# Graph attention with residual and layer norm: three DVE compares per unit, a step buffer between compare and mask, and sums taken by reductions

## The chip, the cores and the metric

The program runs on one core of a Trainium2 chip. The metric is device time of one execution in microseconds. Three timed runs of the kernel before gave 3049.79, 3051.3 and 3052.25 us, median 3051.3.

The engines are called as the profile calls them: PE (TensorE), DVE (VectorE), ACT (ScalarE), POOL (GpSimd) and SP (SyncE, here a queue of DMA issues only).

## The reference

For each of 8 batches of 2048 nodes with 512 features, 8 attention heads of width 64 are computed over a 0/1 adjacency matrix, the heads are concatenated, added to x, and normalised:

```python
h = jnp.einsum('bnf,hfo->bhno', x, W)
s1 = jnp.einsum('bhno,ho->bhn', h, a1)
s2 = jnp.einsum('bhno,ho->bhn', h, a2)
e = leaky_relu(s1[..., :, None] + s2[..., None, :], negative_slope=0.2)
attn = softmax(where(adj > 0, e, -9e15), axis=-1)
h_prime = jnp.einsum('bhnm,bhmo->bhno', attn, h)
x = layernorm(x + heads_concatenated(h_prime))
```

## The kernel before

The exponential of a leaky ReLU of a sum is a product of one factor of the row and one of the column, with one pair of factors where s1 + s2 is positive and another where it is not. So no 2048x2048 exponential is taken. For every head the kernel makes two 0/1 masks: `m_pos` (edge, and sum positive) and `m_neg` (edge, and sum not positive). PE multiplies `m_pos` by `b_both` and `m_neg` by `d_both`, which hold h times the column factor, split in a high and a low half of 16 bits, and a denominator column: 2 x 65 = 130 columns. The row factor `r_row` scales the negative part.

**Tiling.** One unit is one head of one block of 512 rows: 4 row tiles, 16 column chunks of 128. There are 32 units in a batch (4 blocks of 8 heads) and 256 in all. Ahead of the units of a batch stands a split stage of 16 chunks (PE line 473, DVE `split_chunk`, POOL lines 1014 and 1016), which makes `b_both` and `d_both`.

**One unit, in steps.** ACT (`compare`, line 574) writes 14 of the 16 chunks of the step function of s1 + s2 straight into `m_pos`; DVE (`compare`, line 793) writes the other 2, one in each half ("quad") of the unit. DVE then ANDs each half in place with the mask of edges (`make_pos`, line 807) and XORs the whole into `m_neg` (`make_neg`, line 814). PE runs 64 matmuls on `m_pos` (line 499) and 64 on `m_neg` (line 529). DVE copies the positive sums out of PSUM (`take_pos`, line 634), adds the negative sums times `r_row` by four instructions (`take_neg`, line 644), adds high and low halves (line 650) and takes a reciprocal (line 652). POOL divides (lines 970 and 975).

**Order.** Each engine has its own hand-written order, and semaphores join them. In its iteration for unit u DVE does: compare(u+1), the two halves of make_pos(u+1), take_pos(u), make_neg(u+1), in half of the iterations a maximum over x (line 625), take_neg(u), and in three iterations of each block after the first a piece of the layer norm (lines 657 to 674). In the last unit of a batch DVE first makes the scores of the next batch (line 747), on which ACT's compare waits. ACT does compare(u+1) in iteration u, with pieces of the adjacency matrix (line 540) and of x (line 546) between. `m_pos` and `m_neg` have two buffers; compare(u) waits until `m_neg` of unit u-2 is made and the positive sums of unit u-2 are done.

Of the kernel before, what the change touches and what calls it, by code (L numbers as in the profile page):

```python
# [20 lines left out]
P = 128  # L21
# [19 lines left out]
BLK = 512  # L41
QUADS = 2
DVE_SLOTS = {0: (7,), 1: (7,)}

# [16 lines left out]
def gat_kernel(nc, x, adj, W, a1, a2, out):  # L61
# [28 lines left out]
    with ExitStack() as ctx:  # L90
        def sb(name, shape, dt):
            return ctx.enter_context(nc.sbuf_tensor(name, shape, dt))
# [3 lines left out]
        def sem(name, free=None):  # L96

            s = ctx.enter_context(nc.semaphore(name))  # L100
            start[s] = 0 if free is None else free + 1
            return s
# [20 lines left out]
        maskT = [sb(f"maskT{i}", [P, JC // 2, 2 * BLK], FP8) for i in range(2)]  # L123

        m_pos = [sb(f"m_pos{i}", [P, JC // 2, 2 * BLK], FP8) for i in range(2)]
        m_neg = [sb(f"m_neg{i}", [P, JC // 2, 2 * BLK], FP8) for i in range(2)]
        s1_bc = [sb(f"s1_bc{i}", [P, BLK], F32) for i in range(2)]
        adj_in = [sb(f"adj_in{i}", [P, JH * P], I32) for i in range(2)]
# [39 lines left out]
        tiny = sb("tiny", [P, H, O1], BF16)  # L168
        both = sb("both", [P, IT, 2, O1], F32)
        total = [sb(f"total{i}", [P, IT, O1], F32) for i in range(2)]  # L170
# [67 lines left out]
        pos_made = sem("pos_made", free=QUADS)  # L238
        neg_made = sem("neg_made", free=1)
        pos_read = sem("pos_read", free=0)  # L240
        neg_read = sem("neg_read", free=0)
        unit_done = sem("unit_done", free=1)
        pos_summed = sem("pos_summed", free=1)
        total_made = sem("total_made", free=0)
        den_inverted = sem("den_inverted")
# [21 lines left out]
        def slot(bank, it):  # L267
            return ps[:, bank + it // 2, it % 2 * S:(it % 2 + 1) * S]


        both_of_banks = both[:].rearrange("p (k t) l c -> p k (t l c)", t=2)

# [261 lines left out]
        def _(act):  # L534
# [27 lines left out]
            def compare(u, h):  # L562
                act.wait_ge(s1_spread, u + 1)
                act.sem_inc(waited[act.engine], 1)

                act.wait_ge(neg_made, at(neg_made, u - 1))
                act.sem_inc(waited[act.engine], 1)
                act.wait_ge(pos_summed, at(pos_summed, u - 1))
                act.sem_inc(waited[act.engine], 1)
                for qd in range(QUADS):  # L570
                    for c in range(JQ):
                        if c not in DVE_SLOTS.get(qd, ()):
                            j = qd * JQ + c
                            ins = nc.scalar.activation(chunk(m_pos[h % 2], j, 0, BLK), ps[:, BANK_S1 + h % 2, :], ACT.Relu,  # L574
                                                       bias=s2_steep[:, j, h:h + 1], scale=STEEP, saturate=False)
                    ins.then_inc(step_act, 1)
# [43 lines left out]
        def _(dve):  # L620
# [6 lines left out]

            def take_pos(u):

                dve.wait_ge(total_made, at(total_made, u))  # L630
                dve.sem_inc(waited[dve.engine], 1)
                dve.wait_ge(pos_summed, at(pos_summed, u + 1))
                dve.sem_inc(waited[dve.engine], 1)
                V.tensor_copy(both_of_banks, ps[:, 0:2, 0:2 * S]).then_inc(pos_read, 1)  # L634

            def take_neg(u, h, it0):
                hp = h % 2
                dve.wait_ge(pos_read, at(pos_read, u + 1))
                dve.sem_inc(waited[dve.engine], 1)
                dve.wait_ge(unit_done, at(unit_done, u + 1))  # L640
                dve.sem_inc(waited[dve.engine], 1)
                for it in range(IT):
                    sums = both[:, it, :, :].rearrange("p l c -> p (l c)")
                    ins = V.scalar_tensor_tensor(out=sums, in0=slot(2, it), scalar=r_row[:, it0 + it, h:h + 1], in1=sums,  # L644
                                                 op0=ALU.mult, op1=ALU.add)
                    if it == IT - 1:
                        ins.then_inc(neg_read, 1)
                dve.wait_ge(neg_read, at(neg_read, u + 1))
                dve.wait_ge(att_made, at(att_made, u - 1))
                V.tensor_tensor(total[hp][:], both[:, :, 0, :], both[:, :, 1, :], ALU.add).then_inc(total_made, 1)  # L650
                dve.wait_ge(total_made, at(total_made, u + 1))
                V.reciprocal(den_inv[hp][:], total[hp][:, :, O]).then_inc(den_inverted, 1)  # L652
# [127 lines left out]

            def compare(u, h, nth):
                hp = h % 2

                dve.wait_ge(neg_made, at(neg_made, u - 1))
                dve.sem_inc(waited[dve.engine], 1)
                dve.wait_ge(pos_summed, at(pos_summed, u - 1))
                dve.sem_inc(waited[dve.engine], 1)
                dve.wait_ge(s1_loaded[hp], 16 * (nth + 1))
                dve.sem_inc(waited[dve.engine], 1)
                for qd, chunks in DVE_SLOTS.items():  # L790
                    for c in chunks:
                        j = qd * JQ + c
                        ins = V.tensor_scalar(chunk(m_pos[hp], j, 0, BLK).bitcast(FP8_WIDE), s1_bc[hp][:], s2_neg[:, j, h:h + 1],  # L793
                                              STEP_UP, ALU.is_gt, ALU.mult, saturate=False)
                ins.then_inc(step_dve, 1)

            def make_pos(u, h, mask, qd, first_of_block=None):
                hp = h % 2
                if qd == 0:
                    if first_of_block is not None:  # L800
                        for slot in range(2):
                            dve.wait_ge(piece_turned[slot], at(piece_turned[slot], 16 * IT * (first_of_block + 1)))
                            dve.sem_inc(waited[dve.engine], 1)
                    dve.wait_ge(step_dve, at(step_dve, u + 1))
                dve.wait_ge(step_act, at(step_act, QUADS * u + qd + 1))
                js = slice(qd * JQ // 2, (qd + 1) * JQ // 2)
                V.tensor_tensor(words(m_pos[hp][:, js, :]), words(m_pos[hp][:, js, :]),  # L807
                                words(mask[:, js, :]), ALU.bitwise_and).then_inc(pos_made, 1)
# [7 lines left out]

            def make_masks(u, h, mask, nth, first_of_block=None, with_pos=False):
                compare(u, h, nth)
                for qd in range(QUADS):
                    make_pos(u, h, mask, qd, first_of_block)  # L820
                if with_pos:

                    take_pos(u - 1)
                make_neg(u, h, mask)
# [6 lines left out]
            V.nop().then_inc(neg_read, start[neg_read])  # L831
            V.nop().then_inc(total_made, start[total_made])
            V.memset(ones_bf[:], 1.0).then_inc(ones_bf_made, 1)
# [44 lines left out]
            with nc.Fori(0, B, engines=[dve.engine], hint_back_edge=True) as b:  # L878
                batch_start(b)
                for jc in range(JC):  # L880
                    split_chunk(b, jc)
                    if jc == 1:
                        compare(b * UNITS + 1, 1, b * (UNITS // 2))
                    if jc in (4, 6):
                        make_pos(b * UNITS + 1, 1, maskT[0], jc // 2 - 2)
                    if jc == 9:
                        make_neg(b * UNITS + 1, 1, maskT[0])
                    for when, work in ((11, ln_first_half), (12, ln_statistics), (14, ln_apply)):
                        if jc == when:
                            with dve.If(b > 0):  # L890
                                work(KB * b - 1, 1)
                for k in range(KB):
                    g = b * KB + k
                    for h in range(H):
                        unit = k * H + h
                        u = g * H + h
                        if unit == UNITS - 1:
                            turn_s2(b + 1)
                            dve.sem_inc(waited[dve.engine], 1)
                            with dve.If(b < B - 1):  # L900
                                make_masks(u + 1, 0, maskT[0], (g + 1) * (H // 2), g + 1)
                            take_pos(u)
                        elif h == H - 1:
                            make_masks(u + 1, 0, maskT[(k + 1) % 2], (g + 1) * (H // 2), g + 1, with_pos=True)
                        elif unit > 0:
                            make_masks(u + 1, h + 1, maskT[k % 2], g * (H // 2) + (h + 1) // 2, with_pos=True)
                        else:
                            take_pos(u)
                        if unit in TILE_UNIT:
# [156 lines left out]
```

## Time and profile before

| | |
|---|---|
| median of 3 timed runs | 3051.3 us |
| profiled execution, its own time | 3049.79 us |
| its span in the profile | 3048.1 us |
| PE busy | 2650.5 us (87%) |
| DVE busy | 2729.3 us (90%) |
| ACT busy | 2417.2 us (79%) |
| POOL busy | 841.0 us (28%) |
| granted TensorE clock, mean | 0.969 of full speed |

Busy time is the union of an engine's instructions. Instructions of one engine overlap in the record: each starts before the one ahead of it has ended. What an instruction costs its engine in a row of others is therefore the distance from one start to the next, which is shorter than its duration.

### The profile page before, as it was taken

Reading aid. Unit: us, or ns where it says so; the run is one execution under the profiler, and the core shown is the slowest. Engines: PE = TensorE matmul, PEld = TensorE weight load, DVE = VectorE, ACT = ScalarE, POOL = GpSimd, SP = SyncE. Lnnn points to the kernel's source line nnn. Section 1 sums busy time; section 2 is a strip of 40 time slices with the busy share of each in tenths; the row PEclk is TensorE's granted clock in tenths of the full one; section 3 lists DMA queues with packets and bytes.
Section 4 is the critical chain, followed back from the end, with each engine's and each line's share of the span. In section 5 each row is a group of like instructions: output and inputs, shape, how many; then the busy total and the mean of one; then the engine's idle time right before and its main releaser. Section 6 shows DMA issues by size and latency. Waiting matters only on the chain.

```text
span 3048.1 us, 94883 instructions
## 1 busy us (share of the span) xinstructions
PE 2650.5 (87%) x36162; PEld 2275.6 (75%) x36162; DVE 2729.3 (90%) x4505; ACT 2417.2 (79%) x4038; POOL 841.0 (28%) x1011
## 2 busy tenths in 40 slices
PE   4898889989898898988989889898888988889885
PEld 2498875888668885788848888488874988758885
DVE  4899988999889998899988999889998999889996
ACT  2399973999649995599937998389973999739994
POOL 3522116121252213322143221512215121162211
PEclk9999999999999999999999999999999999999998
DMA  6346633575435654267542665337644476345763
GB/s 167 87 104 163 160 103 97 127 168 141 116 83 131 163 137 136 56 155 165 131 111 68 161 163 127 97 84 166 160 112 112 100 160 159 103 105 120 165 144 89
DMA packets 281095, 388.25 MB, mean 127 GB/s; under 512 B 161856, under 2 KB 161856, under 8 KB 280672
## 3 DMA queue, kind: packets, MB, share of 16 engines
q1 hardware_dynamic: 253536, 315.24, 39.3%
q0 software_dynamic: 27136, 67.12, 12.8%
q8 instruction: 296, 4.85, 0.6%
q14 instruction: 127, 1.04, 0.1%
HBM read 313.52 MB, written 34.14 MB: 114 GB/s over the span
## 4 chain that ended last, share of the span: by engine, by line
DVE 40%; issue 25%; PE 23%; ACT 6%; DVEq 2%; POOL 0%; DMA 0%; ACTq 0%; POOLq 0%
DVE m_pos L807 8%; PE ps L473 8%; PE ps L499 7%; DVE both L644 7%; PE ps L529 6%; ACT m_pos L574 6%; DVE m_pos L793 5%; DVE both L634 3%; DVE total L650 3%; DVE m_neg L814 2%; DVE xmax L625 2%; DVE y L674 2%; DVE prod L776 1%; DVE prod_d L779 1%; PE ps L410 1%
## 5 line engine op out<-in xcount | busy, mean ns | idle before, releaser
L574 ACT ACTIVATE m_pos<-ps,s_steep 128x512 fp8e4<-128x512 f32 x3584 | 2179.6, 1081 | 419.9 <-PE ps L424 309.6
L499 PE MATMUL ps<-b_both,m_pos 128*128 128x130 f16 x16384 | 1030.2, 223 | 242.0 <-DVE both L634 220.4
L499 PEld LDWEIGHTS ps<-b_both,m_pos 128*128 128x128 fp8e5 x16384 | 978.6, 99 | 275.0 <-issue 273.8
L529 PE MATMUL ps<-d_both,m_neg 128*128 128x130 f16 x16384 | 989.8, 222 | 46.5 <-DVE both L644 46.1
L529 PEld LDWEIGHTS ps<-d_both,m_neg 128*128 128x128 fp8e5 x16384 | 966.5, 99 | 74.2 <-issue 64.1
L807 DVE TENSOR_TENSOR m_pos<-m_pos,maskT 128x1024 uint32<-128x1024 uint32 x512 | 616.5, 1242 | 78.0 <-ACT m_pos L574 44.0
L814 DVE TENSOR_TENSOR m_neg<-m_pos,maskT 128x2048 uint32<-128x2048 uint32 x256 | 583.9, 2281 | 0.4
L473 PE MATMUL ps<-W_sb,xT 128*128 128x512 f32 x1024 | 462.1, 613 | 39.6 <-DVE prod_d L779 39.6
L540 ACT ACTIVATE adj_cut<-adj_in 128x1024 fp8e4<-128x1024 int32 x264 | 363.7, 1429 | 130.1 <-DMA adj_in<-in_adj 130.1
L970 POOL TENSOR_TENSOR den_scaled<-den_inv,bound 128x4 f32<-128x4 f32 x256 | 62.2, 243 | 1456.7 <-DVE den_inv L652 1396.1
L473 PEld LDWEIGHTS ps<-W_sb,xT 128*128 128x128 f32 x1024 | 200.4, 197 | 295.7 <-issue 240.5
L793 DVE TENSOR_SCALAR m_pos<-s_bc,s_neg 128x512 fp8e5<-128x512 f32 x512 | 288.5, 607 | 52.2 <-issue 32.9
L644 DVE SCALAR_TENSOR_TENSOR both<-ps,r_row,both 128x130 f32<-128x130 f32 x1024 | 288.9, 343 | 30.6 <-PE ps L529 26.0
L975 POOL TENSOR_TENSOR y<-total,den_scaled 128x256 f32<-128x256 f32 x256 | 239.9, 937 | 22.5 <-POOL den_scaled L970 2.3
L634 DVE COPY both<-ps 128x520 f32<-128x520 f32 x256 | 177.1, 692 | 37.2 <-PE ps L499 36.4
L501 PE MATMUL ps<-tiny,ones_bf 128*128 128x65 bf16 x1024 | 200.4, 196 | 0.0
L1016 POOL TENSOR_TENSOR d_both<-prod_d,d_both 128x512 f16<-128x512 f32 x128 | 177.2, 1384 | 9.1
L1014 POOL TENSOR_TENSOR b_both<-prod,b_both 128x512 f16<-128x512 f32 x128 | 143.8, 1124 | 108.1 <-DVE prod L776 105.9
L546 ACT ACTIVATE xT<-ps 128x512 f32<-128x512 f32 x144 | 149.2, 1036 | 14.1 <-PE ps L391 14.1
L948 POOL DMA_DIRECT2D x_sum<-in_x x128 | 117.7, 920 | 130.7 <-DMA x_sum<-in_x 130.0
L391 PE MATMUL ps<-ident,x_in 128*128 128x128 f32 x576 | 94.1, 289 | 39.8 <-DMA x_in<-in_x 39.8
L625 DVE TENSOR_REDUCE xmax<-x_in 128x1 f32<-128x512 f32 x144 | 97.7, 678 | 26.0 <-DMA x_in<-in_x 26.0
(89 smaller groups left out, 1396.1 us busy)
## 6 DMA issues: line engine op xcount, KB each, us to landing
adj_in<-in_adj SPq DMA_DIRECT2D x266, 512.0 KB, 5.0
s_bc<-s_rows SPq DMA_DIRECT2D x258, 256.0 KB, 3.8
x_in<-in_x SPq DMA_DIRECT2D x144, 256.0 KB, 5.2
x_sum<-in_x POOLq DMA_DIRECT2D x128, 256.0 KB, 5.9
y<-in_x POOLq DMA_DIRECT2D x32, 1024.0 KB, 9.8
out<-y SPq DMA_DIRECT2D x32, 1024.0 KB, 7.3
maskT<-adj_cut SPq DMA_TRANSPOSE x264, 4.2
W_sb<-in_L_gnn_W SPq DMA_DIRECT2D x4, 256.0 KB, 7.2
```

The costliest lines, as they stand in the source:

```text
L473: mm = pe.matmul(ps[:, H_BANKS[jc % 3], :], xT[:, fc, jc * P:(jc + 1) * P], W_sb[:, fc, :], start=(fc == 0), stop=(fc == FC - 1))
L499: mm = pe.matmul(acc, mask, b_both[:, j, h, :, :], start=(j == 0), stop=(j == JC - 1))
L501: pe.matmul(acc[:, 0:O1], ones_bf[:], tiny[:, h, :], start=False, stop=False)
L529: mm = pe.matmul(acc, mask, d_both[:, j, h, :, :], start=(j == 0), stop=(j == JC - 1))
L540: nc.scalar.activation(adj_cut8[slot][:], adj_in[slot][:], ACT.Relu, scale=STEEP, saturate=False).then_inc(adj_cut, 1)
L574: ins = nc.scalar.activation(chunk(m_pos[h % 2], j, 0, BLK), ps[:, BANK_S1 + h % 2, :], ACT.Relu, bias=s2_steep[:, j, h:h + 1], scale=STEE ...
L634: V.tensor_copy(both_of_banks, ps[:, 0:2, 0:2 * S]).then_inc(pos_read, 1)
L644: ins = V.scalar_tensor_tensor(out=sums, in0=slot(2, it), scalar=r_row[:, it0 + it, h:h + 1], in1=sums, op0=ALU.mult, op1=ALU.add)
L793: ins = V.tensor_scalar(chunk(m_pos[hp], j, 0, BLK).bitcast(FP8_WIDE), s1_bc[hp][:], s2_neg[:, j, h:h + 1], STEP_UP, ALU.is_gt, ALU.mult, ...
L807: V.tensor_tensor(words(m_pos[hp][:, js, :]), words(m_pos[hp][:, js, :]), words(mask[:, js, :]), ALU.bitwise_and).then_inc(pos_made, 1)
L814: V.tensor_tensor(words(m_neg[hp][:]), words(m_pos[hp][:]), words(mask[:]), ALU.bitwise_xor).then_inc(neg_made, 1)
L975: G.tensor_tensor(y[par][:, :, h * O:(h + 1) * O], total[hp][:, :, 0:O], den_scaled[hp][:].unsqueeze(2).to_broadcast([P, IT, O]), ALU.mult ...
```

## The change

`DVE_SLOTS` gives DVE chunks 6 and 7 of the first half and chunk 7 of the second, so that DVE makes three compares per unit and ACT 13. Both write into a new tile `step`, one buffer per half, and `make_pos` reads `step` and writes `m_pos`. ACT's compare(u) of a half now waits until `make_pos` of that half of unit u-1 is done; its two old waits are gone, and DVE's compare loses the same two. `make_pos` takes over the wait for the positive sums of unit u-2. `take_pos` is now a reduction over the pair (high, low) straight out of PSUM into `total`, `take_neg` a reduction of the same form into `neg_part`, a product with `r_row`, and a sum.

```diff
-DVE_SLOTS = {0: (7,), 1: (7,)}
+DVE_SLOTS = {0: (6, 7), 1: (7,)}
+        step = [sb(f"step{i}", [P, JQ // 2, 2 * BLK], FP8) for i in range(QUADS)]
-        both = sb("both", [P, IT, 2, O1], F32)
+        neg_part = sb("neg_part", [P, IT, O1], F32)
+        def slots(bank):
+            return ps[:, bank:bank + 2, 0:2 * S].rearrange("p k (t l c) -> p k t c l", t=2, l=2)
             def compare(u, h):                                   # ACT
                 act.wait_ge(s1_spread, u + 1)
-                act.wait_ge(neg_made, at(neg_made, u - 1))
-                act.wait_ge(pos_summed, at(pos_summed, u - 1))
                 for qd in range(QUADS):
+                    act.wait_ge(pos_made, at(pos_made, QUADS * (u - 1) + qd + 1))
...
-            def take_pos(u):
-                dve.wait_ge(total_made, at(total_made, u))
-                dve.wait_ge(pos_summed, at(pos_summed, u + 1))
-                V.tensor_copy(both_of_banks, ps[:, 0:2, 0:2 * S]).then_inc(pos_read, 1)
+            def take_pos(u, h):
+                dve.wait_ge(pos_summed, at(pos_summed, u + 1))
+                dve.wait_ge(att_made, at(att_made, u - 1))
+                V.tensor_reduce(total[hp][:], slots(0), AX.X, ALU.add).then_inc(pos_read, 1)
...
-                for it in range(IT):
-                    sums = both[:, it, :, :].rearrange("p l c -> p (l c)")
-                    ins = V.scalar_tensor_tensor(out=sums, in0=slot(2, it), scalar=r_row[:, it0 + it, h:h + 1], in1=sums,
-                                                 op0=ALU.mult, op1=ALU.add)
-                V.tensor_tensor(total[hp][:], both[:, :, 0, :], both[:, :, 1, :], ALU.add).then_inc(total_made, 1)
+                r = r_row[:, it0:it0 + IT, h:h + 1].to_broadcast([P, IT, O1])
+                V.tensor_reduce(neg_part[:], slots(2), AX.X, ALU.add).then_inc(neg_read, 1)
+                V.tensor_tensor(neg_part[:], neg_part[:], r, ALU.mult).then_inc(neg_scaled, 1)
+                V.tensor_tensor(total[hp][:], total[hp][:], neg_part[:], ALU.add).then_inc(total_made, 1)
...
-            def compare(u, h, nth):                              # DVE
+            def compare(h, nth):
-                dve.wait_ge(neg_made, at(neg_made, u - 1))
-                dve.wait_ge(pos_summed, at(pos_summed, u - 1))
                 dve.wait_ge(s1_loaded[hp], 16 * (nth + 1))
-                        ins = V.tensor_scalar(chunk(m_pos[hp], j, 0, BLK).bitcast(FP8_WIDE), s1_bc[hp][:], s2_neg[:, j, h:h + 1],
+                        ins = V.tensor_scalar(chunk(step[qd], c, 0, BLK).bitcast(FP8_WIDE), s1_bc[hp][:], s2_neg[:, j, h:h + 1],
...
+                    dve.wait_ge(pos_summed, at(pos_summed, u - 1))          # make_pos
-                V.tensor_tensor(words(m_pos[hp][:, js, :]), words(m_pos[hp][:, js, :]),
+                V.tensor_tensor(words(m_pos[hp][:, js, :]), words(step[qd][:]),
```

What stands in a row on DVE in one iteration of the units, before (from the copy of the positive sums to the masks of the next unit):

```order
L634 COPY both<-ps 128x520 [waits total_made,pos_summed]
L813 ISA [waits unit_done]
L814 TENSOR_TENSOR m_neg<-m_pos,maskT 128x2048 [waits pos_made]
L624 ISA
L625 TENSOR_REDUCE xmax<-x_in 128x1 [waits x_loaded0]
L644 SCALAR_TENSOR_TENSOR both<-ps,r_row,both 128x130 [waits pos_read,unit_done]
L644 SCALAR_TENSOR_TENSOR both<-ps,r_row,both 128x130 x3
L650 TENSOR_TENSOR total<-both 128x260 [waits att_made,neg_read]
L652 RECIPROCAL den_inv<-total 128x4 [waits total_made]
L793 TENSOR_SCALAR m_pos<-s_bc,s_neg 128x512 [waits neg_made,pos_summed,s1_loaded1]
L793 TENSOR_SCALAR m_pos<-s_bc,s_neg 128x512
```

and the same place on DVE after:

```order
L632 TENSOR_REDUCE total<-ps 128x260 [waits pos_summed,att_made]
L801 ISA [waits unit_done]
L802 TENSOR_TENSOR m_neg<-m_pos,maskT 128x2048 [waits pos_made]
L623 ISA
L624 TENSOR_REDUCE xmax<-x_in 128x1 [waits x_loaded0]
L638 TENSOR_REDUCE neg_part<-ps 128x260 [waits unit_done]
L640 TENSOR_TENSOR neg_part<-neg_part,r_row 128x260 [waits neg_read]
L642 TENSOR_TENSOR total<-total,neg_part 128x260 [waits neg_scaled]
L644 RECIPROCAL den_inv<-total 128x4 [waits total_made]
L780 TENSOR_SCALAR step<-s_bc,s_neg 128x512 [waits s1_loaded1]
L780 TENSOR_SCALAR step<-s_bc,s_neg 128x512 x2
```

The copy and the four fused instructions have become two reductions and a product, there is a third compare, and the first compare has one wait where it had three.

On ACT, one compare of a unit before:

```order
L563 REGISTER_ALU
L574 ACTIVATE m_pos<-ps,s_steep 128x512 [waits s1_spread,neg_made,pos_summed]
L574 ACTIVATE m_pos<-ps,s_steep 128x512 x13
```

and after:

```order
L565 REGISTER_ALU
L568 ISA [waits s1_spread]
L573 ACTIVATE step<-ps,s_steep 128x512 [waits pos_made]
L573 ACTIVATE step<-ps,s_steep 128x512 x5
L568 REGISTER_ALU
L573 ACTIVATE step<-ps,s_steep 128x512 [waits pos_made]
L573 ACTIVATE step<-ps,s_steep 128x512 x6
```

One run of 14 has become runs of 6 and 7, each behind a wait for DVE's mask of the same half of the unit before.

## Rows read from the trace of the kernel before

**Rows 1.** The page: busy us (share of the span) x instructions.
```profile
PE 2650.5 (87%) x36162; PEld 2275.6 (75%) x36162; DVE 2729.3 (90%) x4505; ACT 2417.2 (79%) x4038; POOL 841.0 (28%) x1011
```

**Rows 2.** Busy time by stage: the units of one batch; the split stage of the next.
```profile
core 0: us, PE busy (x) PEld busy (x) DVE busy (x) ACT busy (x) POOL busy (x), PEclk, DMA share, GB/s
884.60:1176.00 291.40, 259.16 (x4246) 246.91 (x4244) 274.61 (x452) 275.18 (x465) 57.55 (x85) 0.98 0.55 131
...
1190.00:1244.00 54.00, 49.31 (x112) 21.47 (x110) 49.83 (x86) 10.37 (x14) 41.16 (x35) 0.94 0.43 110
```

**Rows 3.** Waits: who for whom, us in all, times, longest.
```profile
PE ps L499 <- DVE both L634: 220.4, 198, 3.3
...
DVE m_pos L807 <- ACT m_pos L574: 44.0, 16, 3.0
...
DVE both L644 <- PE ps L529: 26.0, 17, 3.8
```

**Rows 4.** Timeline of DVE, one iteration: start, duration, what, idle before.
```profile
1000.49 0.18 DVE L652 RECIPROCAL den_inv<-total 128x4 f32<-128x4 f32 x1
1000.93 1.24 DVE L793 TENSOR_SCALAR m_pos<-s_bc,s_neg 128x512 fp8e5<-128x512 f32 x2 [0.26 <-issue]
1002.30 2.36 DVE L807 TENSOR_TENSOR m_pos<-m_pos,maskT 128x1024 uint32<-128x1024 uint32 x2
1004.57 0.69 DVE L634 COPY both<-ps 128x520 f32<-128x520 f32 x1
1005.18 2.28 DVE L814 TENSOR_TENSOR m_neg<-m_pos,maskT 128x2048 uint32<-128x2048 uint32 x1
...
1007.98 1.13 DVE L644 SCALAR_TENSOR_TENSOR both<-ps,r_row,both 128x130 f32<-128x130 f32 x4
1009.14 0.43 DVE L650 TENSOR_TENSOR total<-both 128x260 f32<-128x260 f32 x1
1009.60 0.18 DVE L652 RECIPROCAL den_inv<-total 128x4 f32<-128x4 f32 x1
```

**Rows 5.** Timeline of POOL, the same place, then one without a compare beside.
```profile
1000.76 0.19 POOL L970 TENSOR_TENSOR den_scaled<-den_inv,bound 128x4 f32<-128x4 f32 x1 [6.89 <-DVE den_inv L652]
1001.03 0.86 POOL L975 TENSOR_TENSOR y<-total,den_scaled 128x256 f32<-128x256 f32 x1
...
970.45 0.61 POOL L975 TENSOR_TENSOR y<-total,den_scaled 128x256 f32<-128x256 f32 x1
```

**Rows 6.** Timeline of DVE: compares behind the layer norm, and with POOL idle.
```profile
970.00 1.29 DVE L657 BATCH_NORM_STATS2 ln_stats<-y 128x6 f32<-128x512 f32 x2
971.21 0.87 DVE L793 TENSOR_SCALAR m_pos<-s_bc,s_neg 128x512 fp8e5<-128x512 f32 x2
...
1162.18 0.88 DVE L793 TENSOR_SCALAR m_pos<-s_bc,s_neg 128x512 fp8e5<-128x512 f32 x2 [0.18 <-issue]
```

**Rows 7.** Single lines of DVE: duration ns min/median/max.
```profile
L793 DVE TENSOR_SCALAR m_pos<-s_bc,s_neg x512: 467/490/1371, 82.3 to 3007.0; 128x512 fp8e5<-128x512 f32 x171
...
L625 DVE TENSOR_REDUCE xmax<-x_in x144: 671/678/686, 6.2 to 2936.2; 128x1 f32<-128x512 f32 x144
...
L692 DVE TENSOR_REDUCE stat<-s_col x9: 367/370/374, 68.8 to 2993.5; 128x8 f32<-128x128 f32 x9
...
L866 DVE TENSOR_REDUCE w_norm<-ps x1: 692/692/692, 62.5 to 62.5; 128x1 f32<-128x512 f32 x1
```

**Rows 8.** Timeline of ACT around the same iteration.
```profile
992.23 8.28 ACT L574 ACTIVATE m_pos<-ps,s_steep 128x512 fp8e4<-128x512 f32 x14
1000.23 1.22 ACT L540 ACTIVATE adj_cut<-adj_in 128x1024 fp8e4<-128x1024 int32 x1
1001.17 0.76 ACT L546 ACTIVATE xT<-ps 128x512 f32<-128x512 f32 x1
1001.65 8.39 ACT L574 ACTIVATE m_pos<-ps,s_steep 128x512 fp8e4<-128x512 f32 x14
```

**Rows 9.** Timeline of DVE at the end of a batch: the masks of the next one's first unit.
```profile
1176.34 0.89 DVE L793 TENSOR_SCALAR m_pos<-s_bc,s_neg 128x512 fp8e5<-128x512 f32 x2 [0.73 <-DVE s_neg L747]
1180.25 1.22 DVE L807 TENSOR_TENSOR m_pos<-m_pos,maskT 128x1024 uint32<-128x1024 uint32 x1 [3.03 <-ACT m_pos L574]
1184.30 1.22 DVE L807 TENSOR_TENSOR m_pos<-m_pos,maskT 128x1024 uint32<-128x1024 uint32 x1 [2.83 <-ACT m_pos L574]
```

**Rows 10.** Timeline of PE: two row tiles of the positive part.
```profile
997.33 1.07 PE L499 MATMUL ps<-b_both,m_pos 128*128 128x130 f16 x16
...
998.26 1.07 PE L499 MATMUL ps<-b_both,m_pos 128*128 128x130 f16 x16
```

More of the change, by code:

```diff
@@ L238, in gat_kernel @@
         pos_made = sem("pos_made", free=QUADS)
-        neg_made = sem("neg_made", free=1)
+        neg_made = sem("neg_made", free=0)
         pos_read = sem("pos_read", free=0)
@@ L243, in gat_kernel @@
         pos_summed = sem("pos_summed", free=1)
-        total_made = sem("total_made", free=0)
+        neg_scaled = sem("neg_scaled")
+        total_made = sem("total_made")
         den_inverted = sem("den_inverted")
@@ L268, in slot @@
             return ps[:, bank + it // 2, it % 2 * S:(it % 2 + 1) * S]
-        both_of_banks = both[:].rearrange("p (k t) l c -> p k (t l c)", t=2)
+        def slots(bank):
+            return ps[:, bank:bank + 2, 0:2 * S].rearrange("p k (t l c) -> p k t c l", t=2, l=2)
         def chunk(tile, j, i0, n):
@@ L564, in compare @@
                 act.sem_inc(waited[act.engine], 1)
-                act.wait_ge(neg_made, at(neg_made, u - 1))
-                act.sem_inc(waited[act.engine], 1)
-                act.wait_ge(pos_summed, at(pos_summed, u - 1))
-                act.sem_inc(waited[act.engine], 1)
                 for qd in range(QUADS):
+                    act.wait_ge(pos_made, at(pos_made, QUADS * (u - 1) + qd + 1))
+                    act.sem_inc(waited[act.engine], 1)
                     for c in range(JQ):
@@ L573, in compare @@
                             j = qd * JQ + c
-                            ins = nc.scalar.activation(chunk(m_pos[h % 2], j, 0, BLK), ps[:, BANK_S1 + h % 2, :], ACT.Relu,
+                            ins = nc.scalar.activation(chunk(step[qd], c, 0, BLK), ps[:, BANK_S1 + h % 2, :], ACT.Relu,
                                                        bias=s2_steep[:, j, h:h + 1], scale=STEEP, saturate=False)
@@ L626, in max_x @@
                                 apply_absolute_value=True).then_inc(x_maxed, 1)
-            def take_pos(u):
-                dve.wait_ge(total_made, at(total_made, u))
+            def take_pos(u, h):
+                hp = h % 2
+                dve.wait_ge(pos_summed, at(pos_summed, u + 1))
+                dve.wait_ge(att_made, at(att_made, u - 1))
                 dve.sem_inc(waited[dve.engine], 1)
-                dve.wait_ge(pos_summed, at(pos_summed, u + 1))
-                dve.sem_inc(waited[dve.engine], 1)
-                V.tensor_copy(both_of_banks, ps[:, 0:2, 0:2 * S]).then_inc(pos_read, 1)
+                V.tensor_reduce(total[hp][:], slots(0), AX.X, ALU.add).then_inc(pos_read, 1)
             def take_neg(u, h, it0):
                 hp = h % 2
-                dve.wait_ge(pos_read, at(pos_read, u + 1))
-                dve.sem_inc(waited[dve.engine], 1)
+                r = r_row[:, it0:it0 + IT, h:h + 1].to_broadcast([P, IT, O1])
                 dve.wait_ge(unit_done, at(unit_done, u + 1))
-                dve.sem_inc(waited[dve.engine], 1)
-                for it in range(IT):
-                    sums = both[:, it, :, :].rearrange("p l c -> p (l c)")
-                    ins = V.scalar_tensor_tensor(out=sums, in0=slot(2, it), scalar=r_row[:, it0 + it, h:h + 1], in1=sums,
-                                                 op0=ALU.mult, op1=ALU.add)
-                    if it == IT - 1:
-                        ins.then_inc(neg_read, 1)
+                V.tensor_reduce(neg_part[:], slots(2), AX.X, ALU.add).then_inc(neg_read, 1)
                 dve.wait_ge(neg_read, at(neg_read, u + 1))
-                dve.wait_ge(att_made, at(att_made, u - 1))
-                V.tensor_tensor(total[hp][:], both[:, :, 0, :], both[:, :, 1, :], ALU.add).then_inc(total_made, 1)
-                dve.wait_ge(total_made, at(total_made, u + 1))
+                V.tensor_tensor(neg_part[:], neg_part[:], r, ALU.mult).then_inc(neg_scaled, 1)
+                dve.wait_ge(neg_scaled, u + 1)
+                V.tensor_tensor(total[hp][:], total[hp][:], neg_part[:], ALU.add).then_inc(total_made, 1)
+                dve.wait_ge(total_made, u + 1)
                 V.reciprocal(den_inv[hp][:], total[hp][:, :, O]).then_inc(den_inverted, 1)
@@ L779, in split_chunk @@
                 V.tensor_tensor(full_d, bank, kd, ALU.mult).then_inc(hi_d_made, 1)
-            def compare(u, h, nth):
+            def compare(h, nth):
                 hp = h % 2
-                dve.wait_ge(neg_made, at(neg_made, u - 1))
-                dve.sem_inc(waited[dve.engine], 1)
-                dve.wait_ge(pos_summed, at(pos_summed, u - 1))
-                dve.sem_inc(waited[dve.engine], 1)
                 dve.wait_ge(s1_loaded[hp], 16 * (nth + 1))
@@ L815, in make_neg, with make_masks @@
                                 ).then_inc(neg_made, 1)
-            def make_masks(u, h, mask, nth, first_of_block=None, with_pos=False):
-                compare(u, h, nth)
+            def make_masks(u, h, mask, nth, first_of_block=None, before=None):
+                compare(h, nth)
                 for qd in range(QUADS):
                     make_pos(u, h, mask, qd, first_of_block)
-                if with_pos:
-                    take_pos(u - 1)
+                if before is not None:
+                    take_pos(u - 1, before)
                 make_neg(u, h, mask)
@@ L831, in _ @@
             V.nop().then_inc(neg_read, start[neg_read])
-            V.nop().then_inc(total_made, start[total_made])
             V.memset(ones_bf[:], 1.0).then_inc(ones_bf_made, 1)
@@ L882, in _ @@
                     if jc == 1:
-                        compare(b * UNITS + 1, 1, b * (UNITS // 2))
+                        compare(1, b * (UNITS // 2))
                     if jc in (4, 6):
@@ L901, in _ @@
                                 make_masks(u + 1, 0, maskT[0], (g + 1) * (H // 2), g + 1)
-                            take_pos(u)
+                            take_pos(u, h)
                         elif h == H - 1:
-                            make_masks(u + 1, 0, maskT[(k + 1) % 2], (g + 1) * (H // 2), g + 1, with_pos=True)
+                            make_masks(u + 1, 0, maskT[(k + 1) % 2], (g + 1) * (H // 2), g + 1, before=h)
                         elif unit > 0:
-                            make_masks(u + 1, h + 1, maskT[k % 2], g * (H // 2) + (h + 1) // 2, with_pos=True)
+                            make_masks(u + 1, h + 1, maskT[k % 2], g * (H // 2) + (h + 1) // 2, before=h)
                         else:
-                            take_pos(u)
+                            take_pos(u, h)
                         if unit in TILE_UNIT:
```

## The prediction

> **What bounds the kernel now.** The page comes first: DVE and ACT are both close to full [rows 1]. By stage, the two stand almost level in the units of a batch, some 275 us of 291.4 each, while in the split stage PE and DVE are busy and ACT is not [rows 2]. Level shares do not say who leads, so I go to the waits. PE's positive matmuls waited for DVE's take_pos 198 times, nearly once a unit, and DVE waited for ACT's compares only 16 times in 256 units [rows 3]. Those 16 are two per batch, at its end [rows 9]. Between them DVE runs on: the iteration from 1000.49 to 1009.60 is 9.11 us long, and its only idle time of note is 0.26 us ahead of the compares [rows 4]. ACT's compares for the masks at 1002.30 and 1003.44 were the 14 of 992.23, over at 1000.51 [rows 8]; the second half stood ready 2.9 us before DVE came to it. ACT too has no gap, yet it runs ahead: DVE is the chain in the units, and what it gains or loses in an iteration the program gains or loses. There are 30 such iterations per batch (units 1 to 30) and 8 batches.
>
> **The third compare.** A single compare takes 0.490 us [rows 7], two of them 0.87 to 0.89 [rows 6, 9], so one more is 0.40 us from start to start. With POOL's division beside them two take 1.24 us [rows 4]. POOL shows the other side: its product takes 0.61 us alone and 0.86 beside a compare [rows 5]. It is held until the first compare is through, some 0.3 us into it, then runs 0.61 to 1001.89, and the second compare ends 0.28 after it, at 1002.17. They exclude each other. The mask follows at 1002.30, 0.13 later.
>
> Now the same with three, counted from the end of the reciprocal (1000.67). Two of the three waits in front of the compares are gone. They were taken in turn by DVE's queue; I give them 0.11 us each, so the gap of 0.26 shrinks to 0.04 (bounds: nothing saved, all 0.26 saved). POOL is ready at 0.36, as now. Either it goes after compare one (0.37 to 0.98), compare two ends at 1.26, compare three at 1.66, and the mask starts at 1.79; or it goes after compare two (0.77 to 1.38), compare three ends at 1.66, and the mask starts at 1.79 again. Now it starts at 1.63, or at 1.55 where the gap is 0.18, 1.59 in the mean: **+0.20 us**. I count 19 such iterations in a batch (compares of units 2 to 10, 14 to 18, 22 to 26).
> Five have the gap and no division beside (units 12, 20, 28, 30, 31, as at 1162.18 [rows 6]): 0.40 - 0.22 = **+0.18**.
> Six stand behind a piece of the layer norm without a gap (units 11, 13, 19, 21, 27, 29, as at 971.21 [rows 6]): **+0.40**.
> Sum per batch: 19 x 0.20 + 5 x 0.18 + 6 x 0.40 = 7.1 us.
>
> **The sums.** take_pos now costs 0.61 us (1004.57 to 1005.18 [rows 4]). The reduction reads the same 520 elements. A reduction of 512 out of PSUM took 0.692 us and one out of SBUF 0.678 [rows 7], the copy of 520 took 0.69 [rows 4]: so I price it like the copy, no change. take_neg now takes from 1007.98 to 1009.78, 1.80 us. After: reduction 0.69, product 0.43, sum 0.43 (both like line 650), reciprocal 0.18 and three hand-overs of 0.03 (as between line 650's end at 1009.57 and 1009.60): 1.82, **+0.02**. But the new reductions read pairs 65 words apart. The trace has no such read of PSUM. Its one reduction with spread inputs, out of SBUF, took 0.370 us for 128 elements [rows 7] where 128/512 of the 0.533 us that elements take, plus the fixed 0.145, would be 0.278: 0.092 more, or 0.72 ns per element. On 520 that is 0.37 us per reduction, 0.75 per unit. Lower end nothing, upper end 0.75. I take nothing: PSUM serves PE 16 x 130 + 65 columns in 0.93 us [rows 10], 2.3 words per ns, where DVE asks for about one, so even a memory that hands over a pair of words at a time and wastes one of them keeps up. The wait for the negative sums, now 0.44 us sooner out of PSUM, frees PE, which is not late there.
>
> **What does not count.** ACT's 13th compare less frees (1000.23 - 992.23)/14 = 0.57 us [rows 8], off the chain, except at the end of a batch: there DVE stands idle 3.03 and 2.83 us for ACT [rows 9], ACT having started on new scores, and the third compare fits in that idle time. 14 become 13: **-0.57** per batch. The two old waits of ACT never ended last, so taking them away gives nothing. In the split stage PE is the bound [rows 2], and DVE's extra compare lies beside it; without that cover it is 0.4 per batch. Where DVE waits for PE's negative sums (17 times, 26.0 us [rows 3]) a later DVE waits less: -0.4 per batch. The wait for pos_summed moved into make_pos is long over, and it is taken during the compares.
>
> **The new wait of ACT.** Compare(u) may start when the first mask of u-1 is done: 1.22 us after that mask's start plus 0.08. Thirteen run 12 x 0.57 and a last one of about 0.85: over 9.0 us after that mask's start. DVE wants them for its second mask, one iteration plus 1.14 later, 10.25 in the iteration of rows 4 and 9.65 in one without line 625's 0.60. Slack of 0.6 us or more: no cost. Behind the wait stand only ACT's own compares and the pieces of lines 540 and 546, of which a unit's worth fits, 0.94 and 0.48 us [rows 8].
>
> **The sum.** Per batch 7.1 + 30 x 0.02 - 0.57 - 0.4 = 6.7 us, times 8: +54 us on the profiled execution's 3049.8, which is 3104; that execution is 1.5 below the median, so I say **3105 us**. Its own range, by the bounds of gap and hand-overs: 3080 to 3135.
>
> **Rivals.**
> *Spread reads cost (0.25).* Each reduction takes 0.37 us more, as line 692 did [rows 7]. For it: the only reduction with a stride in the trace. Against it: that was SBUF, and PE's rate [rows 10]. Price: 0.75 x 30 x 8 = 180, time 3285; a third of the penalty gives 3165.
> The Trainium skill (Advanced Engine Details and Errata, PSUM Cachelines) says that PSUM has lines of 8 bytes and that every two consecutive elements should lie together; by it each read here would open a new line, which speaks for this rival. No row of this case shows it for PSUM.
>
> *The compares get in before POOL (0.07), the other sign.* With the gap gone compare one starts at 0.04 and all three run 0.40 apart before POOL's product gets its turn, which then runs beside the mask. Mask at 0.04 + 0.8 + 0.49 + 0.13 = 1.46 instead of 1.59, so 19 x -0.13 + 0.9 + 2.4 + 0.6 - 0.97 = 0.5 per batch, and with the whole gap saved 19 x 0.04 and 5 x 0.04 less, -0.5: 3046 to 3055, and if POOL's start slips behind the masks as well, to 3040. It decides from the point at which POOL's product, ready at 0.36, starts after the third compare. Against it: in rows 4 and 5 POOL got in between two compares that stood 0.40 apart.
> The Trainium skill (SBUF — State Buffer, SBUF: two separate sides) calls the port pair that DVE and GpSimd share an exclusive lock, held for the whole instruction by whichever starts first; by that rule the trace agrees with the order that I took.
>
> *ACT's new wait bites (0.05).* If the hand-over is slower by 0.5 us than 0.08, the short iterations are paced by it: up to 0.5 x 30 x 8 = 120 more, 3225. Then DVE's second mask waits for ACT hundreds of times.
>
> *ACT was the pacer (0.05).* It is as full as DVE in the units, and 0.57 less per unit would let DVE close its idle time (291.4 - 274.6 = 16.8 us per batch [rows 2], of which 5.9 at the end [rows 9]). With DVE's own additions of 7.7 against at most 10.9 it would be -3 per batch, 3025. Against it: ACT's lead of 2.9 us.
>
> **How the numbers follow.** Forecast 0.58, rivals 0.25, 0.07, 0.05, 0.05. The range for 8 in 10 runs from 3070, just under the forecast's own, to 3285, the price of the first rival. About 0.2% (6 us) is what can be told from no change. Faster: the pacer and part of the port rival, 0.07. Same: the rest of it and a forecast too dear by 50, 0.05. Slower: 0.88.
>
> **What would show it.** Two reductions of 0.69 us each; if they show about 1.06 the first rival holds. Three compares over about 1.6 us with POOL's product inside. DVE's busy share over 91% with PE waiting longer for take_pos (line 632 after). ACT idle inside the units, some 0.5 to 1 us in each, ended by DVE's mask. DVE's waits for ACT still 16 and about 8 us shorter in all (0.57 + 0.40 eight times). A shorter span, or a DVE that waits for ACT in most units, would prove me wrong.

## The result, and the profile after

| | before | after |
|---|---|---|
| median of timed runs, us | 3051.1 | 3096.8 (3095.6 to 3099.3) |
| ratio to before | | 1.0152 (1.014 to 1.0165) |
| profiled execution, its span | 3048.1 | 3095.8 |

The change made the kernel 46 us slower. 3105 had been forecast, with 3080 to 3135 for that case.

The page after, answering to [rows 1] (busy us, share, instructions):

```profile
PE 2660.4 (86%) x36162; PEld 2283.5 (74%) x36162; DVE 2825.2 (91%) x4249; ACT 2283.5 (74%) x3782; POOL 822.4 (27%) x1011
```

DVE is 96 us busier and ACT 134 us less busy. The waits after (who for whom, us in all, times, longest), answering to [rows 3]:

```profile
PE ps L501 <- DVE total L632: 271.1, 194, 3.5
...
ACT step L573 <- DVE m_pos L795: 204.3, 160, 2.4
...
DVE m_pos L795 <- ACT step L573: 36.7, 15, 2.8
...
DVE neg_part L638 <- PE ps L531: 20.5, 9, 2.6
```

PE waits 51 us longer for take_pos. ACT now waits for DVE's masks 160 times, 1.3 us each in the mean. DVE still waits for ACT only at the ends of batches, 7 us less in all: DVE is the chain, as before, and it has become longer. One iteration on DVE (start, duration, what), answering to [rows 4]:

```profile
1016.29 0.18 DVE L644 RECIPROCAL den_inv<-total 128x4 f32<-128x4 f32 x1
1016.51 1.67 DVE L780 TENSOR_SCALAR step<-s_bc,s_neg 128x512 fp8e5<-128x512 f32 x3
1018.31 2.36 DVE L795 TENSOR_TENSOR m_pos<-step,maskT 128x1024 uint32<-128x1024 uint32 x2
1020.59 0.69 DVE L632 TENSOR_REDUCE total<-ps 128x260 f32<-128x520 f32 x1
1021.20 2.28 DVE L802 TENSOR_TENSOR m_neg<-m_pos,maskT 128x2048 uint32<-128x2048 uint32 x1
1023.39 0.68 DVE L624 TENSOR_REDUCE xmax<-x_in 128x1 f32<-128x512 f32 x1
1023.99 0.69 DVE L638 TENSOR_REDUCE neg_part<-ps 128x260 f32<-128x520 f32 x1
1024.71 0.43 DVE L640 TENSOR_TENSOR neg_part<-neg_part,r_row 128x260 f32<-128x260 f32 x1
1025.17 0.43 DVE L642 TENSOR_TENSOR total<-total,neg_part 128x260 f32<-128x260 f32 x1
1025.64 0.18 DVE L644 RECIPROCAL den_inv<-total 128x4 f32<-128x4 f32 x1
```

The bracket with idle time ahead of the compares is gone. The compares take 1.67 us where two took 1.24. Reciprocal to reciprocal is 9.35 us against 9.11. POOL at the same two places, answering to [rows 5]:

```profile
1016.56 0.19 POOL L957 TENSOR_TENSOR den_scaled<-den_inv,bound 128x4 f32<-128x4 f32 x1 [8.03 <-DVE den_inv L644]
1016.83 0.67 POOL L962 TENSOR_TENSOR y<-total,den_scaled 128x256 f32<-128x256 f32 x1
1025.90 0.41 POOL L957 TENSOR_TENSOR den_scaled<-den_inv,bound 128x4 f32<-128x4 f32 x1 [8.39 <-DVE den_inv L644]
1026.39 0.73 POOL L962 TENSOR_TENSOR y<-total,den_scaled 128x256 f32<-128x256 f32 x1
```

Both orders that the prediction listed occur. At 1016.83 the product comes in behind the first compare and ends at 1017.50. At 1026.39 it comes in behind two and ends at 1027.12, the small product ahead of it having been held to 0.41 us. The mask follows 1.84 us after the end of the reciprocal in the one case, and 1.71 us (from 1025.82 to 1027.53) in the other.

By distances between starts, read event by event and averaged over 8 batches, in us per iteration:

| | compares beside POOL's product (152) | gap, no product (40) | behind the layer norm (48) |
|---|---|---|---|
| reciprocal's end to first compare | 0.244 to 0.007 | 1.391 to 1.171 | 1.620 to 1.594 |
| first compare to first mask | 1.389 to 1.784 | 1.010 to 1.417 | 1.026 to 1.450 |
| first mask to second | 1.154 to 1.143 | 1.143 to 1.142 | 1.143 to 1.143 |
| first take_neg instruction to reciprocal's end | 1.802 to 1.831 | 1.830 to 1.829 | 1.803 to 1.831 |

(The first row of the last two classes contains other work as well; its difference is what counts.) In the first class the mask now follows 1.791 us (0.007 + 1.784) after the reciprocal's end, where it followed after 1.633.

### The profile page after: what moved, and what is told of

Read it like the earlier page. It is cut to its first block, busy times and chain, and to the rows that moved or that the text cites. A ratio compares the mean times of both kernels' runs of the same rounds, so it can differ in the third digit from the quotient of the medians.

```text
span 3095.8 us, 93392 instructions
## 1 busy us (share of the span) xinstructions
PE 2660.4 (86%) x36162; PEld 2283.5 (74%) x36162; DVE 2825.2 (91%) x4249; ACT 2283.5 (74%) x3782; POOL 822.4 (27%) x1011
## 4 chain that ended last, share of the span: by engine, by line
DVE 63%; issue 17%; PE 11%; ACT 4%; DVEq 1%; POOL 1%; ACTq 0%; POOLq 0%
DVE m_neg L802 16%; DVE m_pos L795 10%; DVE step L780 9%; PE ps L475 8%; DVE neg_part L638 5%; ACT step L573 4%; DVE total L632 4%; DVE neg_part L640 3%; DVE total L642 3%; DVE xmax L624 2%; PE ps L501 2%; DVE y L666 2%; DVE ln_stats L653 1%; DVE prod L768 1%; PE ps L531 1%
## 5 line engine op out<-in xcount | busy, mean ns | idle before, releaser
L573 ACT ACTIVATE step<-ps,s_steep 128x512 fp8e4<-128x512 f32 x3328 | 1959.2, 760 | 604.1 <-PE ps L426 304.9
L501 PE MATMUL ps<-b_both,m_pos 128*128 128x130 f16 x16384 | 1052.2, 225 | 293.8 <-DVE total L632 271.1
L501 PEld LDWEIGHTS ps<-b_both,m_pos 128*128 128x128 fp8e5 x16384 | 998.8, 101 | 327.6 <-issue 326.7
L795 DVE TENSOR_TENSOR m_pos<-step,maskT 128x1024 uint32<-128x1024 uint32 x512 | 615.7, 1241 | 70.2 <-ACT step L573 36.7
L780 DVE TENSOR_SCALAR step<-s_bc,s_neg 128x512 fp8e5<-128x512 f32 x768 | 391.9, 566 | 9.5 <-DVE s_neg L739 3.5
L542 ACT ACTIVATE adj_cut<-adj_in 128x1024 fp8e4<-128x1024 int32 x264 | 300.1, 1170 | 131.4 <-DMA adj_in<-in_adj 131.4
L632 DVE TENSOR_REDUCE total<-ps 128x260 f32<-128x520 f32 x256 | 177.4, 693 | 42.5 <-PE ps L501 36.6
L962 POOL TENSOR_TENSOR y<-total,den_scaled 128x256 f32<-128x256 f32 x256 | 203.0, 793 | 22.7 <-POOL den_scaled L957 2.3
L638 DVE TENSOR_REDUCE neg_part<-ps 128x260 f32<-128x520 f32 x256 | 176.9, 691 | 20.8 <-PE ps L531 20.5
L393 PEld LDWEIGHTS ps<-ident,x_in 128*128 128x128 f32 x576 | 75.8, 150 | 58.7 <-issue 45.4
```

The costliest lines, as they stand in the source:

```text
L501: mm = pe.matmul(acc, mask, b_both[:, j, h, :, :], start=(j == 0), stop=(j == JC - 1))
L542: nc.scalar.activation(adj_cut8[slot][:], adj_in[slot][:], ACT.Relu, scale=STEEP, saturate=False).then_inc(adj_cut, 1)
L573: ins = nc.scalar.activation(chunk(step[qd], c, 0, BLK), ps[:, BANK_S1 + h % 2, :], ACT.Relu, bias=s2_steep[:, j, h:h + 1], scale=STEEP, s ...
L632: V.tensor_reduce(total[hp][:], slots(0), AX.X, ALU.add).then_inc(pos_read, 1)
L638: V.tensor_reduce(neg_part[:], slots(2), AX.X, ALU.add).then_inc(neg_read, 1)
L780: ins = V.tensor_scalar(chunk(step[qd], c, 0, BLK).bitcast(FP8_WIDE), s1_bc[hp][:], s2_neg[:, j, h:h + 1], STEP_UP, ALU.is_gt, ALU.mult, s ...
```

## The experiments

**The reductions alone** (`sums_only`). The kernel before with the new take_pos and take_neg.

```diff
-                V.tensor_copy(both_of_banks, ps[:, 0:2, 0:2 * S]).then_inc(pos_read, 1)
+                V.tensor_reduce(total[hp][:], slots(0), AX.X, ALU.add).then_inc(pos_read, 1)
```

> The kernel before with only take_pos and take_neg rewritten as reductions; two DVE compares, masks in place. My theory (the changed kernel is slower because of the third compare, the reductions are nearly free): a reduction costs what the copy did and take_neg grows by 0.03 us, 240 times on the chain, so +7 us, 3058 us, ratio 1.002. Rival (the reductions carry a good part of the +46 us, by what they do to DVE's hand-overs or to PE): +20 us or more, 3071 and up.

Measured 3052.2 us, ratio 1.000 (0.9991 to 1.0009). By themselves the reductions cost nothing that the time shows, which is at most 3 us. Each takes what a contiguous read takes (duration ns min/median/max):

```profile
L640 DVE TENSOR_REDUCE neg_part<-ps x256: 681/691/701, 152.6 to 3027.7; 128x260 f32<-128x520 f32 x128
```

Where the pairs lie 65 words apart in PSUM, the read costs nothing more: that rival of the prediction falls.

**The third compare alone** (`third_only`).

```diff
-DVE_SLOTS = {0: (7,), 1: (7,)}
+DVE_SLOTS = {0: (6, 7), 1: (7,)}
```

> The kernel before with only the third DVE compare; both engines write m_pos in place, all old waits and the old sums stay. My theory: from the first compare to the mask +0.40 us in 240 iterations (96 us), the gap of 0.24 us ahead of it stays, the end of a batch gives back 0.97 x 8 = 8: +88 us, about 3139 us. Rival (what cheapened the third compare in the changed kernel is not the two waits taken off DVE): about +40 us, 3091 us.

Measured 3136.5 us, ratio 1.0275 (1.026 to 1.0291), +85 us. First compare to first mask grew from 1.389 to 1.805 us and the gap stayed at 0.263. So the third compare by itself costs almost twice what the whole change does. The gap and the three compares:

```profile
1028.20 0.18 DVE L652 RECIPROCAL den_inv<-total 128x4 f32<-128x4 f32 x1
1028.64 1.64 DVE L793 TENSOR_SCALAR m_pos<-s_bc,s_neg 128x512 fp8e5<-128x512 f32 x3 [0.26 <-issue]
1030.40 2.36 DVE L807 TENSOR_TENSOR m_pos<-m_pos,maskT 128x1024 uint32<-128x1024 uint32 x2
```

**The third compare with the two waits taken off DVE** (`third_nowait`). To the line above is added

```diff
-                dve.wait_ge(neg_made, at(neg_made, u - 1))
-                dve.sem_inc(waited[dve.engine], 1)
-                dve.wait_ge(pos_summed, at(pos_summed, u - 1))
-                dve.sem_inc(waited[dve.engine], 1)
```

> The kernel before with the third compare and without the two waits on DVE, masks in place: the changed kernel without the step buffers (and with the old sums, which cost the same). If ACT's new wait costs nothing with 13 compares, as I predicted: 3097 us, the time of the changed kernel. If the single step buffer costs even at 13: clearly less, down to 3080 us.

Measured 3089.8 us, ratio 1.0128 (1.0113 to 1.0144). The same place now has 0.06 us between the reciprocal's end and the first compare:

```profile
1031.73 0.18 DVE L652 RECIPROCAL den_inv<-total 128x4 f32<-128x4 f32 x1
1031.97 1.65 DVE L789 TENSOR_SCALAR m_pos<-s_bc,s_neg 128x512 fp8e5<-128x512 f32 x3
1033.75 2.36 DVE L803 TENSOR_TENSOR m_pos<-m_pos,maskT 128x1024 uint32<-128x1024 uint32 x2
```

Taking two waits off, each with the semaphore increment behind it, saves 47 us (0.25 us in 152 iterations, 0.21 in 40: 46). 7 us are left to the changed kernel. The distance from the first mask to the second, where a wait for ACT would show, is 274.2 us over the 240 iterations in both, so ACT's new wait does not hold DVE up with 13 compares. Over the same iterations take_neg is 6.5 us longer in the changed kernel, which would fit the 7; but the reductions alone had shown nothing in the time, so what the 7 us are is not shown.

**The changed kernel with two compares** (`step_two`): `DVE_SLOTS` back to `{0: (7,), 1: (7,)}`.

> The changed kernel with two DVE compares instead of three, so ACT makes 14; step buffers and reductions stay. If ACT's new wait is free at 14 too, the third compare alone made the change slower: DVE loses the gap (46 us), gains 7, so 3012 us. If the single step buffer paces the units at 14 (start one mask late, 13 x 0.57 + 0.85 + 1.30 = 9.56 us after the first mask of the unit before, and no way to run ahead during the layer norm), the iterations without layer norm cannot be shorter than about 9.1 us on average where DVE alone would need 8.5: about +80 us on that, 3060 to 3095 us, and DVE's waits for ACT appear in most units.

Measured 3074.6 us, ratio 1.0077 (1.0062 to 1.0092). Here DVE does wait for the single step buffer. Waits, and one pair of masks on DVE:

```profile
DVE m_pos L795 <- ACT step L573: 101.8, 93, 3.2
...
939.36 0.89 DVE L780 TENSOR_SCALAR step<-s_bc,s_neg 128x512 fp8e5<-128x512 f32 x2
940.37 1.42 DVE L795 TENSOR_TENSOR m_pos<-step,maskT 128x1024 uint32<-128x1024 uint32 x1
942.09 1.23 DVE L795 TENSOR_TENSOR m_pos<-step,maskT 128x1024 uint32<-128x1024 uint32 x1 [0.29 <-ACT step L573]
```

The second mask starts 1.72 us after the first instead of 1.14, of which the view calls only 0.29 idle; the rest lies under the first mask's stretched record. Over the 240 iterations first to second mask takes 357.1 us instead of 274.2.

**Two compares, only the two waits off** (`nowait_before`), masks in place. The diff is the four lines shown for `third_nowait`; `DVE_SLOTS` stays as it was.

> The kernel before, with only the two waits that the change also takes off DVE's compare removed (both had been met on DVE's own order already). My theory: the gap of 0.24 us ahead of the first compare goes in 192 iterations and the chain is DVE's: -45 us, 3006 us. Rival (ACT paces the units, and DVE's gap is only time in which it would wait for ACT anyway): no change, 3051 us, with DVE's waits for ACT up from 16.

Measured 3027.5 us, ratio 0.9917 (0.990 to 0.9933): -24 us, between theory and rival. The gap went (0.244 to 0.012), but first to second mask grew from 1.154 to 1.470 us in the 152 iterations: part of what DVE gained it now waits for ACT. `step_two` differs from this kernel by the step buffers and the reductions together, and takes 47 us more. The reductions are at most a small part of that: 0.3 us alone, and no more than the 7 left above.

**POOL's product moved away from the compares.** The changed kernel, with POOL waiting between its two products (`late_after`, and `late7_after` with the last head of each block left out):

```diff
+                if late:
+                    pool.sem_inc(waited[pool.engine], 1)
+                    pool.wait_ge(pos_made, at(pos_made, QUADS * (u + 3)))
                 G.tensor_tensor(y[par][:, :, h * O:(h + 1) * O], total[hp][:, :, 0:O],
```

> The changed kernel with one wait more on POOL: its product of line 962 waits until DVE has made both masks of the unit after next, so it no longer stands beside the compares. If compares and POOL's product exclude each other, three compares and the hand-over take about 1.42 us instead of 1.78 in 152 iterations: -55 us, 3042 us. If the product then holds up take_pos or make_neg instead (they too could exclude it), up to 0.6 us per unit comes back: 3060 to 3100 us. If the compares are slow for another reason than POOL, no change: 3097 us.

Measured 3078.5 us, ratio 1.0083 (1.0067 to 1.0098). First compare to first mask fell from 1.784 to 1.422 us, as forecast; the product stands beside take_pos instead and is not stretched. First DVE, then POOL:

```profile
1007.50 1.31 DVE L780 TENSOR_SCALAR step<-s_bc,s_neg 128x512 fp8e5<-128x512 f32 x3
1008.93 2.36 DVE L795 TENSOR_TENSOR m_pos<-step,maskT 128x1024 uint32<-128x1024 uint32 x2
1011.21 0.69 DVE L632 TENSOR_REDUCE total<-ps 128x260 f32<-128x520 f32 x1
...
1011.37 0.61 POOL L965 TENSOR_TENSOR y<-total,den_scaled 128x256 f32<-128x256 f32 x1 [3.64 <-DVE m_pos L795]
...
DVE ln_stats L649 <- DMA y<-in_x: 50.6, 10, 10.6
```

The last line, from the waits, is a cost that no theory had: the last head's product came later, and with it the residual's DMA for which the layer norm waits. It had been 10.4 us.

> The changed kernel with the same hold on POOL's product, the last head of a block left out. The first try without that exception gained 18 us, while compares and hand-over fell to 1.42 us as forecast and DVE lost 50 us waiting for the residual's DMA at the layer norm. With the exception that wait should be gone: 0.36 x 128 = -46 us against 3097, so 3051 us, as fast as before. If the lost time had another cause: 3078 us again.

With the last head left out the wait for the residual is back at 10.5 us:

```profile
DVE ln_stats L649 <- DMA y<-in_x: 10.5, 1, 10.5
```

Measured 3045.0 us, ratio 0.998 (0.997 to 0.999): 52 us less than the changed kernel, at 46 forecast. The exclusion of compares and POOL's product is shown by this, in both directions: apart, the three compares take 1.31 us and the product 0.61, beside each other 1.67 and 0.67 to 0.73.

**The same hold in the kernel before** (`late7_before`), and with the two waits off as well (`nowait_late7`).

> The kernel before, with POOL's product of line 975 held until DVE has made the masks of the unit after next, except for the last head of a block, whose product the layer norm waits for. If POOL's product lengthens the compares (1.39 us to the mask instead of 1.01), 0.38 us goes in 128 iterations: -49 us, 3002 us. If ACT paces the units instead, or the product holds up make_neg as long as it did the compares: 3051 us.

> The kernel before with both: two waits off DVE's compare and POOL's product held. By DVE alone -45 - 49 = -94 us, 2957 us. ACT needs some 9.16 us per unit (14 x 0.57, 7/8 of 0.94, half of 0.48), 275 us per 30 iterations where they take 286 now, so it allows at most 11 x 8 = 88 us: if it becomes the bound, 2963 us or more, with DVE's waits for ACT in many units. My theory: 2965 to 2985 us, faster than both kernels.

Measured 3026.7 us (ratio 0.9918, 0.9901 to 0.9934) and 3024.7 us (0.9911, 0.9894 to 0.9927). Each edit alone gives 24 us and both together 26. That is no sum but a floor, and the floor is ACT. Busy time between ACT's first start for unit 2 and its first start for unit 31 of the third batch, first before, then `nowait_late7` (columns as in [rows 2]):

```profile
884.58:1151.71 267.13, 242.18 (x3968) 230.80 (x3965) 252.19 (x408) 266.39 (x449) 51.29 (x78) 0.99 0.59 138
...
880.35:1145.52 265.17, 242.32 (x3976) 231.54 (x3974) 245.91 (x409) 265.17 (x449) 46.07 (x78) 0.99 0.58 139
...
DVE m_pos L803 <- ACT m_pos L574: 120.3, 101, 3.2
```

ACT took 267.1 us for 29 units before and takes 265.2 with no idle time now, and it takes 265.17 to 265.18 in every one of the 8 batches. ACT's own work, 9.16 us per unit by the expectation above, makes 265.6 for 29. So ACT had only 2 us per batch to give, 19 in all; where the other 7 of the 26 came from was not traced. The third row is the second kernel's wait of DVE for ACT, where the kernel before had 44.0 us [rows 3]. My expectation of 88 us of room had set ACT's work for 30 units against DVE's whole 286 us, which hold 14 us at the end of a batch that have nothing to do with ACT's rate.

**A third compare in some heads only** (`third_head1`, `third_heads12`), on top of `nowait_late7`, where ACT is the bound:

```diff
+THIRD_HEADS = (1, 2)
+def slots_of(h):
+    return {0: (6, 7), 1: (7,)} if h in THIRD_HEADS else DVE_SLOTS
```

> The same with a third compare in head 1 alone, 4 per batch: ACT gains 18 us, DVE pays 13. If ACT is the bound: 3005 to 3012 us, between the kernel with heads 1 and 2 and that with none. If not: 3038 us.

> The kernel before with the two waits off DVE's compare, POOL's product held, and a third DVE compare in heads 1 and 2 alone. With two compares everywhere this kernel took 3024.7 us and DVE waited 120 us for ACT, of which 76 us more than at the ends of batches (44 us before). If ACT is its bound, 8 compares less per batch give ACT 4.6 us per batch, 37 us, and cost DVE 8 x 0.41 = 3.3: 2990 to 3005 us. If ACT isn't the bound, DVE's 26 us are added: 3050 us.

Measured 3015.7 us (ratio 0.9882, 0.9867 to 0.9898) and 2996.7 us (0.9834, 0.982 to 0.9847). The second beats both kernels, by 54 and 100 us. DVE's wait for ACT there:

```profile
DVE m_pos L810 <- ACT m_pos L581: 61.6, 51, 3.2
```

Some 18 us above the 44 at the ends of batches are left. The kernel with head 1 alone came out 4 us slower than its range; it gained less in its 4 units per batch (9 us) than the next 4 did (19), and why was not looked into.

## Why the prediction was right, and where its steps missed

- **DVE is the chain.** Right for a change that lengthens DVE: the 85 us of the third compare alone arrived in full. As written, "what it gains or loses the program gains or loses", it was wrong on the gaining side: 45 us taken off DVE gave 24. The step that failed is the reading of ACT as running ahead with room, from the 2.9 us by which its compares were early in one iteration; it had 2 us per batch. It didn't touch the forecast, since DVE became slower.
- **The third compare beside POOL's product.** +0.20 per iteration forecast; measured -0.237 for the gap and +0.395 for the compares, +0.158. The mask's place after the change was right: 1.79 us behind the reciprocal forecast, 1.791 measured (1.84 in one order of POOL's product and 1.71 in the other, where I had 1.79 for both). What was off is the place before, 1.59 taken and 1.633 measured: the short gap of 0.18 stands in 40 of the 152 iterations, and I had given it half.
- **Gap without product** +0.18 forecast, +0.19 measured. **Behind the layer norm** +0.40 forecast, +0.40 measured.
- **The sums.** +0.02 forecast, +0.03 measured from take_neg's start to the reciprocal's end, nothing in the time of the kernel that has them alone. The upper bound of 0.75 from the strided reduction out of SBUF had nothing in it. The case against it, PE's rate into PSUM, pointed the right way; that it is the reason is argued, not shown.
- **End of a batch.** -0.57 forecast. From the reciprocal's start to the second mask 9.12 us before (1175.18 to 1184.30) and 8.51 after (1195.12 to 1203.63), -0.61.
- **ACT's new wait.** No cost forecast at 13 compares, none found: first to second mask is the same 274.2 us with it and without. With 14 on ACT and one fewer on DVE the slack is used up, and step buffers and sums together cost 47 us.
- **The sum.** 6.7 us per batch forecast. From the first m_neg of one batch to that of the next the time grew by 6.7, 6.9, 6.7, 6.8, 6.4, 5.2 and 4.5 us (the third from 368.4 to 375.1). The stretch behind the last one grew by 5.5 and the one ahead of the first shrank by 1.1: 47.7 us between the two profiled executions, 46 between the medians. Eight times 6.7 was 54. The term that was too dear is the one beside POOL's product: 0.042 us too much in 152 iterations is 6 us, and the other misses cancel to within 1. Why the last two distances grew by less is not shown.
- **The range.** Its upper end does not follow from its own bound. With nothing of the gap saved every iteration grows by 0.40, which gives 12 + 0.6 - 0.57 - 0.4 = 11.6 us per batch and 3144 us, not 3135. The kernel that keeps the gap, `third_only`, took 3136.5.
- **The signs.** Three compares took 1.67 us and each reduction 0.69. DVE's waits for ACT were 15 and 7.3 us shorter, at 16 and 8 forecast. ACT's waits for DVE's mask came in 160 units and were longer than the 0.5 to 1 us forecast, 1.3.
- **The rivals.** The strided reads fell by the run of the reductions alone. The compares getting in before POOL did not happen. ACT's wait did not bite, and ACT was not the pacer, but stood next to being it.

## What to carry to other kernels

Two engines that both look full can each be the bound within 1%, as here (267.1 and 265.2 us). Before pricing a gain, compare the time that the other engine needs for the same stretch of work, without the ends where it has nothing to do. Work moved from one such engine to the other paid here only where the receiving one was waiting: a third compare in all heads cost 85 us, and in two heads of eight, once DVE had been freed, it gave 28. And look for waits that the engine's own order has already met: two of them with their increments in front of an instruction cost 47 us here, 0.21 to 0.25 us each time.

## What the runs showed of the hardware

A VectorE compare from SBUF and a GpSimd product exclude each other: two compares beside the product took 1.24 us and alone 0.87 to 0.89, the product 0.61 alone and up to 0.86 beside them. Beside the reduction out of PSUM the product kept its 0.61 us. By the Trainium skill (SBUF — State Buffer, SBUF: two separate sides) a GpSimd instruction and a VectorE instruction that runs in a 2-port mode take a shared port pair exclusively; by that rule the trace agrees, if the compare runs in such a mode, which no row names.

The reduction over pairs 65 words apart ran at the rate of the contiguous copy (0.691 us for 520 words, copy 0.692). The one strided reduction out of SBUF had been dearer: 0.370 us for 128 words, where my estimate for contiguous ones is 0.28 (0.678 for 512 [rows 7], less 384 words at 1.06 us per 1024, the difference between a mask of 2048 words [rows 4] and one of 1024 [rows 9]). The Trainium skill (Advanced Engine Details and Errata, PSUM Cachelines) wants every two consecutive elements side by side in PSUM; for this VectorE read the measurement shows no price, and the measurement decides.
